# Moving two output products of the slots from the first edge layer to later ones

**Profile.** The page is one execution under the profiler, slowest core; times in us unless marked ns, Lnnn a source line. Parts: engine busy times, 40 slices in busy tenths (PEclk is TensorE's granted clock), DMA queues, the critical chain, the costliest instruction groups (busy, mean ns, idle before and its releaser), DMA issues. The chain is left out here.

```text
span 2304.5 us, 50250 instructions
## 1 busy us (share of the span) xinstructions
PE 1939.2 (84%) x12179; PEld 1572.2 (68%) x12179; DVE 1733.1 (75%) x6173; ACT 1282.8 (56%) x2943; POOL 1675.5 (73%) x1677
## 2 busy tenths in 40 slices
PE   5887999999999999999466665777688888888885
PEld 4776888889999999999344444555455555555554
DVE  2665667677777777777577777999878888888885
ACT  2544555555555555565366665777655555555553
POOL 4666677777777777777477766777568888888885
PEclk9998999999999999999799996555599999999997
DMA  4879888788655665555477774555422222222220
GB/s 115 151 142 137 169 172 189 167 189 193 192 182 182 203 201 192 183 181 187 135 203 202 204 201 126 145 148 144 129 77 78 75 75 78 74 73 75 72 66 15
DMA packets 373968, 329.59 MB, mean 143 GB/s; under 512 B 95050, under 2 KB 286606, under 8 KB 373904
## 3 DMA queue, kind: packets, MB, share of 16 engines
q1 hardware_dynamic: 320052, 254.59, 41.5%
q0 software_dynamic: 50176, 73.50, 13.2%
q10 hardware_dynamic: 3696, 1.06, 0.2%
HBM read 136.63 MB, written 180.33 MB: 138 GB/s over the span
## 5 line engine op out<-in xcount | busy, mean ns | idle before, releaser
L982 POOL DMA_INDIRECT gs_l<-y_table,src_row x392 | 396.4, 1011 | 153.0 <-issue 95.0
L821 POOL DMA_INDIRECT gs<-in_x_dram,src_idx x196 | 199.7, 1019 | 131.1 <-issue 55.2
L1284 POOL DMA_INDIRECT out_dram<-fin_at,final_to x196 | 229.3, 1170 | 49.2 <-issue 49.2
L995 PE MATMUL pt_l<-ident,gs_l 128*128 128x128 f32 x392 | 109.2, 371 | 178.7 <-DMA gs_l<-y_table,src_row 176.8
L1268 POOL DMA_INDIRECT gs_at<-x_table,src_row x196 | 194.5, 993 | 75.2 <-issue 32.8
L832 POOL DMA_INDIRECT row_of_node<-slot_row,slot_to x196 | 193.5, 987 | 65.3 <-issue 65.0
L840 POOL DMA_INDIRECT src_row<-row_of_node,src_idx x196 | 196.7, 1003 | 59.7 <-issue 59.7
L825 POOL DMA_INDIRECT gd<-in_x_dram,dst_idx x196 | 188.9, 964 | 61.7 <-issue 61.7
L995 PEld LDWEIGHTS pt_l<-ident,gs_l 128*128 128x128 f32 x392 | 48.2, 172 | 254.1 <-issue 115.0
L787 DVE TENSOR_TENSOR u<-ob,cf 128x512 f32<-128x512 f32 x98 | 67.5, 689 | 192.6 <-PE ob L571 192.6
L550 PE MATMUL yb<-MG,r 128*128 128x128 f32 x1568 | 198.2, 282 | 0.0
(11 more groups left out here) (178 smaller groups left out, 5903.5 us busy)
## 6 DMA issues: line engine op xcount, KB each, us to landing
x_in<-in_x_dram SPq DMA_DIRECT2D x98, 256.0 KB
y_table<-y1s SPq DMA_DIRECT2D x98, 256.0 KB
y_table<-y2s SPq DMA_DIRECT2D x98, 256.0 KB
x_table<-x1s SPq DMA_DIRECT2D x98, 256.0 KB
out_dram<-fins SPq DMA_DIRECT2D x98, 256.0 KB
skip_in_l<-skip_rows SPq DMA_DIRECT2D x196, 128.0 KB
dst_wide<-dst_list SPq DMA_DIRECT2D x49, 256.5 KB
y_table<-rows_s SPq DMA_DIRECT2D x98, 128.0 KB
```

What stands on the lines that cost most here:

```text
L821: nc.gpsimd.indirect_dma_start(out=gs[h][:, j, :], out_offset=None, in_=a["x"], in_offset=bass.IndirectOffsetOnAxis(ap=m.src_idx[:, col:co ...
L982: nc.gpsimd.indirect_dma_start(out=gs[q][:, j, :], out_offset=None, in_=src_table, in_offset=bass.IndirectOffsetOnAxis(ap=m.src_row[:, col ...
L995: last = nc.tensor.transpose(pt[q % 2][:, j * P:(j + 1) * P], gs[q][:, j, :], m.ident[:, :])
L1284: nc.gpsimd.indirect_dma_start(out=out, in_=fin[q][:, j, :], in_offset=None, out_offset=bass.IndirectOffsetOnAxis(ap=m.final_to[:, col:col ...
```

**Starting point.**

| | us |
|---|---|
| median of three runs | 2306.74 (2301.18 to 2314.99) |
| profiled execution, its time | 2306.2 |
| its span | 2304.5 |
| TensorE busy | 1939.2 (84%) |
| VectorE busy | 1733.1 (75%) |
| GpSimd busy | 1675.5 (73%) |
| ScalarE busy | 1282.8 (56%) |
| first indirect DMA of the second layer | at 1120.16 |
| first of the third layer | at 1387.66 |
| first of the attention | at 1664.67 |

**Computes.**

```python
def _gin_conv(h, src, dst, eps, W1, b1, W2, b2):
    agg = jax.ops.segment_sum(h[src], dst, num_segments=50000)
    z = (1.0 + eps) * h + agg
    return jax.nn.relu(z @ W1 + b1) @ W2 + b2
xs = [x]; h = x                       # x: 50000 x 128, float32
for l in range(3):
    h = _gin_conv(h, src, dst, ...)   # 25000 edges, sorted by dst
    xs.append(h)
x = layernorm(x + concat(xs) @ Wf + bf)
x = layernorm(x + attention(x, src, dst, edge_attr_64))
```

**Patch.** The first edge layer no longer multiplies `xdT` (the slot's x) by W0f or `re` by the output half of MG1. It stores both factors as they lie, [128, 256] per unit, in two new tensors in memory. The second layer loads `re` again and adds its product in PSUM; the third loads x and does the same. `skip_rows` is written once and read once; the second layer adds the constant in one VectorE instruction, where it had two. SyncE's and the rings' programs follow.

```diff
 # first stage, SyncE
                     sp.wait_ge(rows_out[h], i + 1)
-                    sp.dma_start(edge_rows(m.y1_table, edge + N), rows_s[h][:, :, 0:P]
+                    sp.dma_start(edge_rows(m.y1_table, edge + N), rows_s[h][:, :, :]
                                  ).then_inc(rows_stored[h], 16)
-                    sp.dma_start(edge_rows(m.skip_rows, edge), rows_s[h][:, :, P:2 * P]
-                                 ).then_inc(rows_stored[h], 16)
+                    sp.wait_ge(xdT_ready[h], i + 1)
+                    settle(sp, passed_sp)
+                    sp.dma_start(m.slot_x[:, bass.DynSlice(edge, ET)], xdT[h][:, :]).then_inc(xd_stored[h], 16)
+                    sp.wait_ge(re_ready[h], i + 1)
+                    settle(sp, passed_sp)
+                    sp.dma_start(m.slot_r1[:, bass.DynSlice(edge, ET)], re[h][:, :]).then_inc(re_stored[h], 16)
 # first stage, TensorE
-                pe.wait_ge(xdT_ready[h], i + 1)
                 reuse(pe, rows_out[1 - h], i + h)
                 for j in range(ER):
                     cut = slice(j * P, (j + 1) * P)
-                    nc.tensor.matmul(e2[:, j, :], re[h][:, cut], m.MG1[:, :], start=True, stop=True,
-                                     skip_group_check=True)
-                    last = nc.tensor.matmul(e2[:, j, P:2 * P], xdT[h][:, cut], m.W0f[:, :], start=False,
-                                            stop=True, skip_group_check=True)
+                    last = nc.tensor.matmul(e2[:, cut], re[h][:, cut], m.MG1[:, 0:P], start=True, stop=True)
 # first stage, ScalarE
                 act.wait_ge(te_done[h], i + 1)
-                reuse(act, rows_done[h], i)
+                reuse(act, xd_stored[h], 16 * i)
                 reuse(act, z_ready[h], i)
                 nc.scalar.activation(xdT[h][:, :], e0[:, 1, :], ACT.Copy).then_inc(xdT_ready[h], 1)
...
                 reuse(act, rows_done[h], i)
+                reuse(act, re_stored[h], 16 * i)
                 nc.scalar.activation(re[h][:, :], e1[:, 0, :], ACT.Relu, bias=m.b1[:, 0:1]
...
-                nc.scalar.activation(rows_s[h][:, :, :], e2[:, :, :], ACT.Copy).then_inc(rows_out[h], 1)
+                nc.scalar.activation(rows_s[h].rearrange("p j d -> p (j d)"), e2[:, 0:ET], ACT.Copy
+                                     ).then_inc(rows_out[h], 1)
 # later edge layers, SyncE
+            def load_own(n, q):
+                reuse(sp, rows_done, n - RING + 1)
+                sp.dma_start(own_in[q][:, :], (m.slot_x if final else m.slot_r1)[:, bass.DynSlice(n * ET, ET)]
+                             ).then_inc(own_loaded[q], 16)
...
-            pipeline(sp, UNITS, [(load_skip, -1), (store, 5 if final else 4)])
+            straight(UNITS, [(load_own, -1)] + [(load_skip, -1)] * final + [(store, 5 if final else 4)])
 # later edge layers, TensorE
+                pe.wait_ge(own_loaded[q], 16 * use(n, q))
                 if final:
                     for j in range(ER):
-                        last = nc.tensor.matmul(pr[q % 2][:, j, 0:P], re[q][:, j * P:(j + 1) * P], m.G3[:, :],
-                                                start=True, stop=True)
+                        cut = slice(j * P, (j + 1) * P)
+                        nc.tensor.matmul(pr[q % 2][:, j, 0:P], own_in[q][:, cut], m.W0f[:, :],
+                                         start=True, stop=False)
+                        last = nc.tensor.matmul(pr[q % 2][:, j, 0:P], re[q][:, cut], m.G3[:, :],
+                                                start=False, stop=True)
...
                 for j in range(ER):
-                    last = nc.tensor.matmul(pr[q % 2][:, j, :], re[q][:, j * P:(j + 1) * P], m.MG2[:, :],
-                                            start=True, stop=True)
+                    cut = slice(j * P, (j + 1) * P)
+                    nc.tensor.matmul(pr[q % 2][:, j, :], re[q][:, cut], m.MG2[:, :], start=True, stop=True,
+                                     skip_group_check=True)
+                    last = nc.tensor.matmul(pr[q % 2][:, j, P:2 * P], own_in[q][:, cut], m.MG1[:, P:2 * P],
+                                            start=False, stop=True, skip_group_check=True)
 # second layer, VectorE
-                nc.vector.tensor_tensor(s_out[q][:, :, :], pr[q % 2][:, :, P:2 * P], skip_in[q][:, :, :],
-                                        ALU.add).then_inc(part_ready, 1)
-
-            def add_constant(n, q):
-                dve.wait_ge(part_ready, n + 1)
-                nc.vector.tensor_tensor(s_out[q][:, :, :], s_out[q][:, :, :], m.cf[:, 0:ER, :], ALU.add
-                                        ).then_inc(sum_ready, 1)
+                nc.vector.tensor_tensor(s_out[q][:, :, :], pr[q % 2][:, :, P:2 * P], m.cf[:, 0:ER, :],
+                                        ALU.add).then_inc(sum_ready, 1)
```

More of the change, by code:

```diff
@@ L83, in lay_out @@
     m.skip_rows = nc.dram_tensor("skip_rows", (EP, D), F32).ap()
+    m.slot_x = nc.dram_tensor("slot_x", (P, EP), F32).ap()
+    m.slot_r1 = nc.dram_tensor("slot_r1", (P, EP), F32).ap()
     m.row_of_node = nc.dram_tensor("row_of_node", (N, 1), I32).ap()
@@ L409, in nodes_and_first_layer @@
         re = sb2("re", [P, ET])
-        rows_s = sb2("rows_s", [P, ER, 2 * P])
+        rows_s = sb2("rows_s", [P, ER, P])
         chain = [ps(f"chain{h}", [P, NT]) for h in range(2)]
@@ L416, in nodes_and_first_layer @@
         e1 = ps("e1", [P, 2, ET])
-        e2 = ps("e2", [P, ER, 2 * P])
+        e2 = ps("e2", [P, 512])
         x_loaded = pair("x_loaded")
@@ L461, in nodes_and_first_layer @@
         rows_stored = pair("rows_stored")
+        xd_stored = pair("xd_stored")
+        re_stored = pair("re_stored")
+        passed_sp = sem("passed_sp")
         passed_dve = sem("passed_dve")
@@ L525, in _ @@
                     sp.wait_ge(s[h], 16 * STEPS)
-                sp.wait_ge(rows_stored[h], 32 * STEPS)
+                for s in (rows_stored, xd_stored, re_stored):
+                    sp.wait_ge(s[h], 16 * STEPS)
         @block.tensor
@@ L671, in edge_out @@
                 act.wait_ge(rows_done[h], i + 1)
-                reuse(act, rows_stored[h], 32 * i)
-                nc.scalar.activation(rows_s[h][:, :, :], e2[:, :, :], ACT.Copy).then_inc(rows_out[h], 1)
+                reuse(act, rows_stored[h], 16 * i)
+                nc.scalar.activation(rows_s[h].rearrange("p j d -> p (j d)"), e2[:, 0:ET], ACT.Copy
+                                     ).then_inc(rows_out[h], 1)
             def root(i, h, n):
@@ L916, in edge_layer @@
         re = ring("re", [P, ET])
+        own_in = ring("own_in", [P, ET])
         skip_in = ring("skip_in", [P, ER, P])
@@ L930, in edge_layer @@
         gathered = ring_of_sems("gathered")
+        own_loaded = ring_of_sems("own_loaded")
         skip_loaded = ring_of_sems("skip_loaded")
@@ L942, in edge_layer @@
         sum_ready = sem("sum_ready")
-        part_ready = sem("part_ready")
         shift_ready = sem("shift_ready")
@@ L1086, in add_skip @@
                 dve.wait_ge(rows_done, n + 1)
-                dve.wait_ge(skip_loaded[q], 16 * use(n, q))
                 if final:
+                    dve.wait_ge(skip_loaded[q], 16 * use(n, q))
                     reuse(dve, x1_ready, n - RING + 1)
@@ L1139, in _ @@
             else:
-                pipeline(dve, UNITS, [(sums, 1), (add_skip, 3), (add_own, 1), (add_constant, 3)])
+                pipeline(dve, UNITS, [(sums, 1), (add_skip, 3), (add_own, 1)])
 def attention(nc, m, a, out):
```

**Outcome.** New time over old: 1.0148, so slower.

The changed kernel takes 2343.46 us (median of four, 2340.73 to 2347.90), the kernel before on the same chip 2310.86 us: 1.0148 times as long, with a 95% interval of 1.0105 to 1.0190. The profiled execution spans 2345.9 us, 41.4 us more than the one of before.

A forecast was written before the change was run, and what follows sets the result against it. GpSimd's indirect DMAs were taken to bound the first stage's second part, with DMA engines at 0.85 in its first; +5, +8, +2 and +4 us gave 2306.7 + 19 = 2326 us, range 2285 to 2372.

The forecast's parts named there:

- TensorE's relief: First edge layer: passes narrowed or removed save TensorE at most 101.4 us over 85 units, 2.4 us a step.
- The first part of the stage: First stage, 100 to 500 us: with DMA engines at 0.85, waiting for the xdT store exceeds TensorE's saving, +8 us.
- The sum's term for the wait: First stage: xdT rewritten only after its store lands, about 5 us to land; 1 to 2 us of wait a step.
- the last store in the burst: First stage: new stores take the last place, where one began at 836.81 and ScalarE rewrote xdT at 842.02.
- The second part: First stage, 500 to 1100 us: GpSimd holds the step at 20.6 us; wait mostly absorbed by TensorE's saving, +5 us.
- the rival: Experiments' theory: 256 KB more stored a step, so whichever buffer waits, it waits as long; 2333 us or more; no chance given.
- The later layers: Second layer: two more products fit, +2 us; third: overfill up to 70 us, but TensorE probably regains its clock, +4 us.

**Why the prediction was right, and what it sized wrong.**

The main cause of the slow-down is one wait in the first half of the first stage: ScalarE may not rewrite its copy of the slots' x, xdT, before the store of the copy of the step before has landed. In runs side by side the changed kernel took 2355.5 us, and with a second buffer for xdT (and the loops unrolled by two for it) 2310.1 us, against 2316.9 us for the kernel before. In their traces the second buffer gave back 34.4 of the 36.5 us that the first stage had grown by. With one buffer, the same bytes and no unrolling, but that store issued earlier in SyncE's program, the kernel took 0.9964 of the time before; the changed kernel was not in that set of runs and took 1.0148 and 1.0178 in the two in which it was.

**Direction and mechanism: right.** The prediction said that the new store has to land before the buffer is used again, and that in the part where the DMA engines are busiest this costs more than TensorE's relief. It forecast 19 us more in all; 32.6 us more were measured (2343.46 against 2310.86), inside the range. That range was 87 us wide; the likeliest value, 2326 us, lay 17 us under the measured one.

**The first part of the stage: the term that was mis-sized.** It stood at +8 us for the first 400 us, and +5 us for the rest. The stage as a whole grew by 36.0 us, and 28.7 us of that came before GpSimd was through with its scatter of row numbers (the first gather that follows it, at the same point of the program, started at 611.8 us before and at 640.5 us after). In the runs side by side it was 42.8 us (610.3 and 653.1 us). The sum's term for the wait came from a step of the second part, where the last store of the burst had 5 us to land. In the first part a store of xdT took 13.0 us from its start to ScalarE's release, and it also began 14.5 us after xdT was written, for SyncE had the norms of the step before to wait for. Side by side, ScalarE's waits for landed stores before 600 us went from 54.1 to 105.4 us.

**Which store waits: wrong.** The prediction looked at the last store in the burst. A step has two units of slots, each with its own xdT and its own store. In the changed kernel's trace all 18 waits for a store of xdT before 600 us are those of the step's first xdT (5.94 and 5.99 us in two consecutive steps), though its store begins some 3 to 4 us before the second one's; side by side it was 20 of 23. A likely reason is that the first is rewritten first, and that the second store has landed by the time that wait is over.

**The second part: small as forecast, its reason not there.** One to two microseconds of wait a step, mostly absorbed, were assumed there, +5 us. Between 500 and 1080 us the changed kernel waited 2.4 us in all for the store of xdT, 7.2 us in the runs side by side. Behind the scatter the stage was 7.3 us longer than before in the first pair of traces and 6.3 us shorter side by side, so the size of this term is not settled. That TensorE's relief counts for little there did hold: side by side, its busy time from 600 to 1080 us fell from 475.9 to 451.6 us, while GpSimd did 369 and 370 instructions. A large part of the gaps that TensorE gained became waits for gathers, 26.5 us of them between 500 and 1080 us.

**Where the relief went.** What TensorE no longer does in the first stage was put at 2.4 us a step at most. The passes of the product that stays, half as wide now, took 50.0 us for 82 units, where the sum had taken them to cost as much as the ones that went, 65.3 us for 85; that makes it 2.7 us a step, some 132 us in 49 steps. With both new stores left out, the kernel took 2313.0 us where the kernel before took 2329.0 us: 16 us less. In the second part GpSimd holds the step: without the new stores it still issued one DMA per 1.31 us, with TensorE busy 441 of 480 us. In the first part the landing of stores probably does: even without the new stores ScalarE waited 63.0 us for the store of y1s before 600 us, and a shorter step only reaches that wait sooner. No run took that wait away, so this half is argued and not shown. With two buffers for xdT the same happens, 82.3 us of wait for y1s where there were 54.1 us, at nearly the same length of the stage. So the rival, that a wait moves to the next buffer, is right for the wait and wrong for the time: the extra bytes cost about 5 us (2318.1 us with them and two buffers, 2313.0 us without any of the new stores; the ranges of the single runs overlap). In the profiled executions of these two the first stage alone was 9.4 us longer with them, and the later layers, which this does not explain, 7.8 us shorter.

**The later layers: near enough.** Predicted were +2 us for the second and +4 us for the third, measured +0.3 and +2.2 us. The second layer had room: TensorE went from 154 of 230 us to 173 of 200 us. In the third the fuller TensorE did get its clock back, from 0.53 to 0.99, that is from about the 1.2 to about the 2.4 GHz level, with 943 matmul passes in 210 us where there had been 619; and the 70 us that the old clock could have cost did not come. It brought no time either, since VectorE was busy 196.7 of 210 us and GpSimd issued one DMA per 1.34 us. The attention, which the change does not touch, was 2.9 us longer, but only 0.6 us in the runs side by side.

The Trainium skill, in Perfetto Trace Analysis, section "Optimization Strategy", says that the same gap repeating on the engine that should be full can mean too few buffers. This case agrees in part: the gap of ScalarE at xdT, 78.6 us in 23 instances, went with the second buffer, but ScalarE is not the engine that should be full here; TensorE and GpSimd stood behind it. The Trainium skill, in DMA: Bandwidth & Descriptors, section "Rules for kernel authors", advises to issue a DMA early and wait on its semaphore late. The run with the store put forward agrees, 0.9964 of the kernel before, where the changed kernel took 1.0148 and 1.0178 in other sets of runs.

Still open is why stores land so slowly early in the stage. GpSimd's scatter of single row numbers runs there, and no run took it away; but its presence alone is not enough, for it ran until 627.0 us, and from the start of the store to ScalarE's release it took 14.4 us for the store begun at 130.5 us, 13.0 us at 217.6 us, 9.0 us at 395.4 us and only 6.6 us at 442.3 us:

```profile
442.32 0.60 SPq L501 DMA_DIRECT2D slot_x<-xdT  x1
...
448.88 0.38 ACT L665 ACTIVATE xdT<-e 128x256 f32<-128x256 f32 x1 [1.66 <-DMA slot_x<-xdT]
```

**What to carry to other kernels.**

Storing a working buffer turns it into one that is free only when the store has landed, and that starts when the issuing engine's program gets to it, not when the data is ready: add up both delays against the time until the buffer is written again, in the slowest stretch of the stage. Before counting on work taken off a full engine, look for a second one that is as full (here GpSimd at 0.98 us busy and 0.31 us of gap per DMA) and for a wait that will only be reached sooner. When one wait is taken away and another appears in its place, judge by the stage's length, not by the sum of waits.

**What the runs showed of the hardware that was not expected.**

The same program differed by 18 us between chips or sets of runs (2310.9 and 2329.0 us for the kernel before), more than some of the effects looked for. Within one stage the first xdT store of a step took very different times to land. For the six begun between 72 and 218 us for which ScalarE waited, it was 10.8 to 14.4 us from the start of the store to ScalarE's release (DMA share 0.84 and 167 GB/s from 100 to 500 us). In the second part (0.65, 202 GB/s from 500 to 1100 us) ScalarE rewrote xdT 5.4 us after the start of its store with no wait for it, so it had landed sooner than that: more bytes per second went along with less delay.

```profile
821.36 0.61 SPq L501 DMA_DIRECT2D slot_x<-xdT  x1
...
826.78 0.36 ACT L665 ACTIVATE xdT<-e 128x256 f32<-128x256 f32 x1
```
